# Attention block with a gated output: projections and transposes in 64-row pairs, masks ahead of the products, the rotary bias on ScalarE

## The chip, the cores and the metric

The kernel runs on one core of one Trainium2 chip. The metric is the time of one execution on the device in microseconds (us); lower is better. The engines are named as the profile names them: PE is TensorE (matmuls and transposes; PEld is its loading of weights), DVE is VectorE, ACT is ScalarE, POOL is GpSimd, SP is SyncE, which here only issues transfers.

## The reference

The input x is (4, 512, 256): 4 batches of 512 tokens. There are 16 heads of 16 channels. `scale` is 1/4.

```python
xn = _layernorm(x, axis=-1)
qkv = xn @ Wqkv.T + bqkv                    # q, k, v; to 16 heads
q = _rope(q); k = _rope(k)                  # x * cos + x_rot * sin
att = jnp.einsum('bhqd,bhkd->bhqk', q, k) * scale
att = jax.nn.softmax(jnp.where(causal, att, -jnp.inf), axis=-1)
y = jnp.einsum('bhqk,bhkd->bhqd', att, v)
s = y.transpose(0, 2, 1, 3).reshape(b, t, c) @ Wo.T + bo
mixed = jnp.einsum('btd,rde->bte', xn, factors) / math.sqrt(rank) + bias
x = x + s * _silu(mixed)
```

## The kernel before

**Precision.** The projections keep close to float32 by splitting each operand into a rounded high part and the low rest, and by adding three products (high·high, high·low, low·high). With a contraction over 256 channels, in two halves `k`, one output tile takes six matmuls (`products`). The pair "ScalarE writes the high part, VectorE subtracts it to get the low part" recurs after each transpose.

**Steps.** All work is a list of steps `(kind, batch, number)`, and each engine walks the list and does its own share:
- `turn_x` transposes the normalised x (two steps per batch, four 128x128 transposes each). `project_qk` (four per batch) gives 128 rows of q or k, `project_vg` (four per batch) v and the gate for 128 tokens, `project_o` (two per batch) the output projection. `sum_factors` adds the 8 factor matrices once, at the start.
- The rotary embedding works on "units" of 8 heads. `project_qk` on VectorE reads the projection from PSUM twice, once times cos, once times sin (L803, L805), the bias added in the same instruction. `rotate` adds the crossed halves, `high` and `low` split the result, and `stack` copies it by DMA into `stack_q` and `stack_k`, where a head has 64 partitions: the even head of a pair on partitions 0 to 63, the odd one on 64 to 127.
- `maxima` computes q·k for the row maxima (L519) and VectorE reduces them (L830); `shift` transposes the maxima (L640), and they are put into two spare rows of `stack_q`, so that `scores` (L548) come out with the maximum subtracted. ScalarE takes their exponential (L942). `values` multiplies the probabilities by v (L482), `take_o` copies the result, `turn_o` transposes it (L674), `turn_y` transposes y (L679).

**Rows of the array.** `maxima` and `scores` come in pairs of PSUM banks, one bank for the even, one for the odd head. Their matmuls contract over 62 or 64 partitions, alternately the lower and the upper half of the array. The causal masks are added by bf16 matmuls from the identity (L500), also on 64 rows, behind the products of the pair; for the entries in `JOINED` two pairs of products come first, and then both sets of masks. Projections, transposes and `values` contract over all 128 partitions.

**Order and buffers.** `CHAINS`, `ATTENTION`, `MAXIMA`, `VALUES_AT` and `END` are tables of due times, and `plan()` sorts them into one order for all engines. PSUM's 8 banks are handed out in turn in the order of the steps (`ring_place`), one bank to a step. TensorE waits for a bank until the step that held it 8 places earlier has been read (`taken`).

## Time and profile before

| | |
|---|---|
| median of 3 runs | 223.49 us |
| the three runs | 221.63, 223.49, 223.69 us |
| span of the profiled execution | 221.5 us |
| PE, DVE, ACT, POOL busy in it | 209.9, 165.8, 137.1, 112.8 us |

The profiled execution's span, from its first to its last instruction, is 0.1 us below the lowest of the three timed runs; its time is not listed apart from those. An engine's busy time is the union of its instructions. The end of a matmul in the records is modelled, so the start of one to the start of the next tells more than its duration.

### The profile page before, as it was taken

Reading aid. Unit: us, or ns where it says so; the run is one execution under the profiler, and the core shown is the slowest. Engines: PE = TensorE matmul, PEld = TensorE weight load, DVE = VectorE, ACT = ScalarE, POOL = GpSimd, SP = SyncE. Lnnn points to the kernel's source line nnn. Section 1 sums busy time; section 2 is a strip of 40 time slices with the busy share of each in tenths; the row PEclk is TensorE's granted clock in tenths of the full one; section 3 lists DMA queues with packets and bytes.
Section 4 is the critical chain, followed back from the end, with each engine's and each line's share of the span. In section 5 each row is a group of like instructions: output and inputs, shape, how many; then the busy total and the mean of one; then the engine's idle time right before and its main releaser. Section 6 shows DMA issues by size and latency. Waiting matters only on the chain.

```text
span 221.5 us, 5568 instructions
## 1 busy us (share of the span) xinstructions
PE 209.9 (95%) x2193; PEld 141.4 (64%) x2193; DVE 165.8 (75%) x271; ACT 137.1 (62%) x268; POOL 112.8 (51%) x104
## 2 busy tenths in 40 slices
PE   6999998988999999999999999999999999999992
PEld 2478866656657556676875576658757565585571
DVE  7469659969999896976995779769965996832053
ACT  2242280295766584985447996992269568969940
POOL 7783969793480610450679500442770029249902
PEclk9999999999999999999999999999999999999997
DMA  5995815216100440161045400026145000002002
GB/s 174 350 357 187 191 65 198 73 57 202 37 0 9 154 133 1 37 205 53 4 143 186 156 3 6 3 76 205 60 153 182 0 9 3 3 9 95 3 0 95
DMA packets 15789, 21.46 MB, mean 97 GB/s; under 512 B 2068, under 2 KB 9236, under 8 KB 15764
## 3 DMA queue, kind: packets, MB, share of 16 engines
q1 hardware_dynamic: 15248, 20.06, 27.4%
q0 software_dynamic: 192, 0.52, 1.0%
q10 hardware_dynamic: 324, 0.52, 0.7%
q8 instruction: 17, 0.28, 0.6%
q14 instruction: 8, 0.07, 0.1%
HBM read 6.16 MB, written 2.10 MB: 37 GB/s over the span
## 4 chain that ended last, share of the span: by engine, by line
PE 70%; DVE 19%; POOL 3%; issue 3%; ACT 2%; DMA 1%; ACTq 0%; DVEq 0%; POOLq 0%
PE ring_ps L482 15%; DVE rowmax L830 12%; PE ring_ps L548 10%; PE ring_ps L519 9%; PE ring_ps L605 8%; PE ring_ps L624 6%; PE ring_ps L492 5%; PE ring_ps L500 5%; PE ring_ps L568 4%; PE ring_ps L674 3%; PE ring_ps L640 2%; DVE rowmax L837 2%; PE ring_ps L679 1%; DMA stack_k<-parts 1%; DVE by_sin L805 1%
## 5 line engine op out<-in xcount | busy, mean ns | idle before, releaser
L830 DVE TENSOR_REDUCE rowmax<-ring_ps 128x2 f32<-128x768 f32 (+3 forms) x100 | 85.7, 906 | 16.2 <-PE ring_ps L500 15.8
L942 ACT ACTIVATE probs<-ring_ps 128x512 f32<-128x512 f32 x160 | 83.6, 611 | 22.3 <-PE ring_ps L500 11.1
L519 PE MATMUL ring_ps<-stack_k,stack_q 62*128 62x512 f32 (+3 forms) x256 | 37.0, 354 | 2.6 <-DVE rowmax L830 1.5
L482 PE MATMUL ring_ps<-probs,vaug 128*17 128x256 f32 (+3 forms) x528 | 37.8, 426 | 0.0
L548 PE MATMUL ring_ps<-stack_q,stack_k 64*128 64x128 f32 (+3 forms) x256 | 36.3, 353 | 0.8 <-DVE rowmax L830 0.4
L500 PE MATMUL ring_ps<-ident_bf,masks 64*128 64x128 bf16 (+1 forms) x640 | 36.4, 210 | 0.0
L712 POOL TENSOR_TENSOR parts<-parts 128x1024 fp32r<-128x1024 f32 x7 | 16.7, 2382 | 26.8 <-ACT parts L913 26.8
L519 PEld LDWEIGHTS ring_ps<-stack_k,stack_q 62*128 62x128 f32 x256 | 20.9, 186 | 12.1 <-issue 5.5
L482 PEld LDWEIGHTS ring_ps<-probs,vaug 128*17 128x17 f32 x528 | 13.9, 97 | 20.8 <-issue 15.8
L548 PEld LDWEIGHTS ring_ps<-stack_q,stack_k 64*128 64x128 f32 x256 | 20.7, 186 | 8.1 <-issue 5.7
L624 PE MATMUL ring_ps<-wvg_sb,xnT 128*128 128x512 f32 x96 | 25.1, 405 | 0.0
L500 PEld LDWEIGHTS ring_ps<-ident_bf,masks 64*128 64x128 bf16 x640 | 17.7, 95 | 10.4 <-issue 6.2
L605 PE MATMUL ring_ps<-xnT,wqk_sb 128*128 128x512 f32 x84 | 22.0, 406 | 0.7 <-DVE xnT L740 0.7
L1047 POOL TENSOR_TENSOR vaug<-vaug,bias_sb 128x512 f32<-128x512 f32 x8 | 9.4, 1191 | 23.4 <-ACT gate L924 23.4
L624 PEld LDWEIGHTS ring_ps<-wvg_sb,xnT 128*128 128x128 f32 x96 | 17.3, 188 | 4.2
L1071 POOL TENSOR_TENSOR result<-result,gate 128x512 f32<-128x512 f32 x6 | 7.7, 1284 | 21.6 <-DVE result L868 21.6
L707 POOL TENSOR_TENSOR parts<-parts,by_sin 128x512 f32<-128x512 f32 x7 | 9.0, 1286 | 18.3 <-DVE by_sin L805 18.3
L605 PEld LDWEIGHTS ring_ps<-xnT,wqk_sb 128*128 128x128 f32 x84 | 15.1, 188 | 4.2 <-DVE xnT L740 0.8
L923 ACT ACTIVATE vaug<-ring_ps 128x256 f32<-128x256 f32 x16 | 6.1, 383 | 18.5 <-PE ring_ps L624 15.3
L837 DVE TENSOR_REDUCE rowmax<-ring_ps 128x1 f32<-128x512 f32 (+3 forms) x24 | 12.0, 550 | 7.0 <-PE ring_ps L500 7.0
L966 ACT ACTIVATE oT<-ring_ps 128x512 f32<-128x512 f32 x15 | 9.0, 601 | 9.1 <-PE ring_ps L482 9.1
L492 PE MATMUL ring_ps<-wo_sb,yT 128*128 128x256 f32 x96 | 13.9, 291 | 0.2 <-DVE yT L760 0.2
(95 smaller groups left out, 279.3 us busy)
## 6 DMA issues: line engine op xcount, KB each, us to landing
stack_q<-parts SPq DMA_DIRECT2D x48, 128.0 KB, 2.6
stack_k<-parts SPq DMA_DIRECT2D x42, 128.0 KB, 2.6
probs<-factors SPq DMA_DIRECT2D x2, 1024.0 KB, 9.0
out<-result SPq DMA_DIRECT2D x8, 256.0 KB, 2.1
xbuf<-x SPq DMA_DIRECT2D x3, 512.0 KB, 8.3
xbuf<-x SPq DMA_DIRECT2D x2, 256.0 KB, 2.9
probs<-wqk SPq DMA_DIRECT2D x2, 256.0 KB, 4.4
stack_k<-parts POOLq DMA_DIRECT2D x4, 128.0 KB, 3.6
```

The lines of the kernel that those rows point to most:

```text
L482: mm = pe.matmul(ps[32 * s:32 * s + HD + 1, first:end], vaug[:, b % 2, j, h, :], probs[:, slot, col + first - j * P:col + end - j * P], st ...
L492: mm = pe.matmul(ps[:, s * C:(s + 1) * C], yT[:, a, k, t * P:(t + 1) * P], wo_sb[:, m, k, :], start=(k == 0 and n == 0 and s == 0), stop=( ...
L500: return pe.matmul(diagonal[:, :, half * ROWS:(half + 1) * ROWS], masks[rows, of_maxima, half, :], own, start=False, stop=(half == 1))
L519: pe.matmul(ps[:, col:col + (tile + 1) * P], qk[b % 2][0][rows, h // SIDES, tile * P:(tile + 1) * P], qk[b % 2][1][rows, h // SIDES, 0:(ti ...
L548: pe.matmul(ps[:, col:col + T - j * P], qk[b % 2][1][side(h), h // SIDES, j * P:(j + 1) * P], qk[b % 2][0][side(h), h // SIDES, j * P:T], ...
L605: mm = pe.matmul(ps[:, :], wqk_sb[:, a, k, i * P:(i + 1) * P], xnT[:, m, k, :], start=(n == 0), stop=(n == len(products) - 1))
L624: mm = pe.matmul(ps[:, :], xnT[:, a, k, i * P:(i + 1) * P], wvg_sb[:, m, k, :], start=(n == 0), stop=(n == len(products) - 1))
L712: eng.tensor_tensor(parts[:, i, 1], rotated[i], parts[:, i, 0].bitcast(F32), ALU.subtract).then_inc(rotary_signal(kind, b, i), 1)
L830: taking = dve.tensor_reduce(of_both, keys, AX_X, ALU.max)
L837: taking = dve.tensor_reduce(found[:, column:column + many], keys, AX_X, ALU.max)
L942: act.activation(probs[:, chunk % PROB_SLOTS, :], ps[:, :], ACT.Exp, scale=float(HD) ** -0.5).then_inc(taken[kind], 1)
L1047: last = pool.tensor_tensor(v, v, bias_v.unsqueeze(1).broadcast_to([P, QT, H // 2, HD]), ALU.add)
```

## The change

**64-row matmuls.** `half_products` does two projection tiles at once, in two banks. In the first turn bank 0 takes the contraction over partitions 0 to 63 and bank 1 that over 64 to 127; in the second turn they swap. Each of the 12 full-height matmuls of two tiles so becomes two matmuls of 64 rows, and the two of a pair stand on different halves of the array. The first turn is a step of its own (`begin_qk`, `begin_vg`, `begin_o`), the second keeps the old name and waits on `s_halves` until the first has left the array. `turn_tiles` transposes in the same way: each 128x128 transpose becomes two of 64 rows, into two banks. `values`, `sum_factors`, the transposes of batch 0's x and of the last y, and the last `project_o` stay at 128 rows.

**Masks first.** In every pair of `maxima` or `scores` the masks now start the bank and the products are added; for a joined entry both sets of masks come first and then both sets of products.

**Rotary bias.** For all units but the first of batch 0, ScalarE reads the projection once and adds the bias (`biased`), VectorE multiplies by cos (`by_cos`, 1024 columns from SBUF), and GpSimd by sin, just before its two rotate instructions.

**Start.** The first half of the factors is loaded right behind batch 0's x, ahead of the q and k weights, and summed before `turn_x`; the second half is summed between the two q and k units. 20 instead of 24 and 2 instead of 5 matmuls warm TensorE up.

**Bias of v.** GpSimd no longer adds it to v. `bias_o`, six matmuls once, adds its product with Wo to the output bias.

**Order.** Each engine has its own written order (`ORDERS`), with the bank of each step in `FIRST_BANKS`; a projection pair, a transpose and an attention pair hold two neighbouring banks each.

```diff
-WARM_UP = 24
-KEEP_WARM = 5
+WARM_UP = 20
+KEEP_WARM = 2
 MAX_CHUNKS = 10
 EXP_CHUNKS = 10
 FILLS = 4
 EARLY_FILLS = 3
-REPEAT = (1, 1, 1, 1)
...
             for half in range(2):
                 tiles = slice(half * QT // 2, (half + 1) * QT // 2)
                 sp.dma_start(xbuf[:, 0, tiles], x_v[0, :, tiles]).then_inc(s_first_x[half], 16)
+            load_factors(sp, 0)
             raw = wqk.rearrange("(k p) n -> p k n", p=P)
             for u in range(UNITS):
                 sp.dma_start(raw_qk[:, :, 2 * P * u:2 * P * (u + 1)], raw[:, :, 2 * P * u:2 * P * (u + 1)]
@@ -437,13 +505,12 @@
             sp.dma_start(cos_t[:], cos).then_inc(s_tables, 16)
             sp.dma_start(sin_t[:], sin).then_inc(s_tables, 16)
             sp.dma_start(bqk_sb[:], bqk).then_inc(s_tables, 16)
-            for k in range(KC):
-                sp.dma_start(fac[:, k], factors[:, k * P:(k + 1) * P, :].rearrange("r p e -> p r e")
-                             ).then_inc(s_fac[k], 16)
+            load_factors(sp, 1)
             sp.dma_start(raw_v, wv.rearrange("(k p) n -> p k n", p=P)).then_inc(s_wv, 16)
             sp.dma_start(raw_o, wo.rearrange("(k p) n -> p k n", p=P)).then_inc(s_wo, 16)
             sp.dma_start(bias_sb[:], bias_rows).then_inc(s_bias, 16)
-            for kind, b, i in steps:
+            sp.dma_start(bias_v[:], bv).then_inc(s_bias, 16)
+            for kind, b, i in orders["sync"]:
...
+        def half_products(pe, banks, turn, operands):
+
+
+
+            last = []
+            for n, at in enumerate(operands):
+                last = []
+                for which, (bank, (lhs, rhs, columns)) in enumerate(zip(banks, at)):
+                    rows = side(which + turn)
+                    last.append(pe.matmul(bank[:, columns], lhs[rows], rhs[rows], start=(turn == 0 and n == 0),
+                                          stop=(turn == 1 and n == len(operands) - 1)))
+            return last
+
+        def first_turn_done(pe, last, step):
+
+            for mm in last:
+                halves[0] += 1
+                mm.then_inc(s_halves, 1)
+            halved_at[step] = halves[0]
+
+        def turn_tiles(pe, banks, tiles, column):
+
+
+            for tile, at in zip(tiles, column):
+                for n, bank in enumerate(banks):
+                    mm = pe.transpose(bank[0:math.prod(tile.shape[1:]), at * ROWS:(at + 1) * ROWS], tile[side(n)],
+                                      ident[side(n), side(n)])
+            return mm
...
             own = ident_bf[rows, rows].unsqueeze(1).broadcast_to([ROWS, diagonal.shape[1], ROWS])
             return pe.matmul(diagonal[:, :, half * ROWS:(half + 1) * ROWS], masks[rows, of_maxima, half, :], own,
-                             start=False, stop=(half == 1))
-
-        def maxima_products(pe, step):
+                             start=(half == 0), stop=(half == 1))
...
+                elif kind == "begin_qk":
+                    wait_two_banks(pe, ("project_qk", b, i))
+                    if b == 0:
                         pe.wait_ge(s_split, count("split", 0, i // 2))
                     pe.wait_ge(taken["turn_x"], count("turn_x", b, KC - 1))
-                    for n, (k, (a, m)) in enumerate(products):
-                        mm = pe.matmul(ps[:, :], wqk_sb[:, a, k, i * P:(i + 1) * P], xnT[:, m, k, :],
-                                       start=(n == 0), stop=(n == len(products) - 1))
-                    mm.then_inc(done_pe[kind], 1)
+                    first_turn_done(pe, half_products(pe, both_banks(("project_qk", b, i)), 0,
+                                                      qk_operands(b, i, products)), ("project_qk", b, i))
+                elif kind == "project_qk" and i % 2:
+                    pe.wait_ge(s_halves, halved_at[(kind, b, i - 1)])
+                    for mm in half_products(pe, both_banks((kind, b, i - 1)), 1, qk_operands(b, i - 1, products)):
+                        mm.then_inc(done_pe[kind], 1)
...
-                    for k in range(KC):
-                        pe.wait_ge(s_fac[k], 16)
-                        for r in range(RANK):
-                            mm = pe.matmul(ps[:, k * C:(k + 1) * C], ident[:], fac[:, k, r, :],
-                                           start=(k == 0 and r == 0), stop=(k == KC - 1 and r == RANK - 1))
+                    pe.wait_ge(s_fac[i], 16)
+                    for r in range(RANK):
+                        mm = pe.matmul(ps[:, 0:C], ident[:], fac[:, i, r, :], start=(r == 0), stop=(r == RANK - 1))
                     mm.then_inc(done_pe[kind], 1)
...
-                    both = {"maxima": maxima_products, "scores": score_products}[kind](pe, step)
+                    products_of = {"maxima": maxima_products, "scores": score_products}
+                    both = banks_of[kind](pe, step)
+                    mask_of[kind](pe, both)
                     if step in joined:
                         second = joined[step]
-                        both_second = {"maxima": maxima_products, "scores": score_products}[second[0]](pe, second)
-                    mask_of[kind](pe, both).then_inc(done_pe[kind], 2)
+                        both_second = banks_of[second[0]](pe, second)
+                        mask_of[second[0]](pe, both_second)
+                    products_of[kind](pe, step, both).then_inc(done_pe[kind], 2)
                     if step in joined:
-                        mask_of[second[0]](pe, both_second).then_inc(done_pe[second[0]], 2)
+                        products_of[second[0]](pe, second, both_second).then_inc(done_pe[second[0]], 2)
...
-                eng.wait_ge(taken["project_qk"], count("project_qk", b, 2 * i + 1))
+                eng.wait_ge(*qk_taken(b, 2 * i + 1))
+                if (b, i) in BY_SCALAR:
+                    n = biased_units.index((b, i)) + 1
+                    before = of_units.index((b, i))
+                    if before:
+                        wait_rotary(eng, "rotate", *of_units[before - 1])
+                    eng.tensor_tensor(by_sin[:], biased[i], sin_t[:].unsqueeze(1).broadcast_to([P, 2, T]), ALU.mult
+                                      ).then_inc(s_by_sin, 1)
+                    eng.wait_ge(s_by_sin, n)
+                    eng.wait_ge(s_by_cos, n)
                 eng.tensor_tensor(rotated[i][:, 0, :], rotated[i][:, 0, :], by_sin[:, 1, :], ALU.subtract)
                 eng.tensor_tensor(rotated[i][:, 1, :], rotated[i][:, 1, :], by_sin[:, 0, :], ALU.add
...
+                elif kind == "project_qk" and (b, i // 2) not in BY_SCALAR:
+                    if projected.index((b, i)) == 0:
                         dve.wait_ge(s_tables, 48)
-                    dve.wait_ge(done_pe[kind], n)
-                    if n > 2 and i % 2 == 0:
-                        old_b, old_i = projected[n - 2]
-                        wait_rotary(dve, "rotate", old_b, old_i // 2)
+                    dve.wait_ge(done_pe[kind], count(kind, b, i))
...
+                elif kind == "by_cos":
+                    dve.wait_ge(*qk_taken(b, 2 * i + 1))
+                    dve.tensor_tensor(rotated[i], biased[i], cos_t[:].unsqueeze(1).broadcast_to([P, 2, T]), ALU.mult
+                                      ).then_inc(s_by_cos, 1)
...
+                elif kind == "project_qk" and (b, i // 2) in BY_SCALAR:
+                    act.wait_ge(done_pe[kind], count(kind, b, i))
+                    n = biased_units.index((b, i // 2))
+                    if n == 0:
+                        act.wait_ge(s_tables, 48)
+                    if b > 0 and i % 2 == 0:
+                        wait_stack(act, b - 1, i // 2)
+                    act.activation(biased[i // 2][:, i % 2, :], ps[:, :], ACT.Identity, bias=bqk_sb[:, i:i + 1], scale=1.0
+                                   ).then_inc(s_biased, 1)
...
+                elif kind == "split_bias":
+                    pool.wait_ge(s_bias, 16 * 2)
+                    wide = bias_v[:].unsqueeze(2).broadcast_to([P, KC, P])
+                    pool.tensor_copy(bias_v_split[:, 0], wide).then_inc(s_bias_split, 1)
+                    pool.wait_ge(s_bias_split, 1)
+                    pool.tensor_tensor(bias_v_split[:, 1], wide, bias_v_split[:, 0].bitcast(F32), ALU.subtract
+                                       ).then_inc(s_bias_split, 1)
                 elif kind == "bias_vg":
                     if b == 0:
-                        pool.wait_ge(s_bias, 16)
+                        pool.wait_ge(s_bias, 16 * 2)
                     pool.wait_ge(taken["project_vg"], count("project_vg", b, QT - 1))
-                    for h in range(2):
-                        heads = slice(h * H // 2, (h + 1) * H // 2)
-                        bias_v = bias_sb[:, 0:C].rearrange("p (h d) -> p h d", h=H)[:, heads]
-                        v = vaug[:, b % 2, :, heads, 0:HD]
-                        last = pool.tensor_tensor(v, v, bias_v.unsqueeze(1).broadcast_to([P, QT, H // 2, HD]), ALU.add)
-                    last.then_inc(s_values, 1)
-                    bias_g = bias_sb[:, C:2 * C].unsqueeze(1).broadcast_to([P, QT, C])
+                    bias_g = bias_sb[:, 0:C].unsqueeze(1).broadcast_to([P, QT, C])
                     pool.tensor_tensor(gate[:, b % 2], gate[:, b % 2], bias_g, ALU.add).then_inc(s_gate_z, 1)
```

TensorE's order in batch 2's q and k projections, `project_qk 2 2` and `2 3`. L605 is a projection, L679 `turn_y`, L519 maxima, L548 scores, L500 masks. Before:

```order
L500 MATMUL ring_ps<-ident_bf,masks 128x2x64 x4
L605 MATMUL ring_ps<-xnT,wqk_sb 128x512 x6
L548 MATMUL ring_ps<-stack_q,stack_k 128x256 x4
L519 MATMUL ring_ps<-stack_k,stack_q 128x512 x2
L500 MATMUL ring_ps<-ident_bf,masks 128x2x64 x4
L500 MATMUL ring_ps<-ident_bf,masks 128x64 x4
L605 MATMUL ring_ps<-xnT,wqk_sb 128x512 x6
L679 MATMUL ring_ps<-ident,y 128x128 x4
L519 MATMUL ring_ps<-stack_k,stack_q 128x384 x2
L519 MATMUL ring_ps<-stack_k,stack_q 128x128 x2
L500 MATMUL ring_ps<-ident_bf,masks 128x2x64 x4
```

The same place now. L546 is a projection's 64-row turn (12 matmuls, 6 pairs), L562 a 64-row transpose, L621 masks, L643 maxima, L675 scores:

```order
L562 MATMUL ring_ps<-ident,rowmax 8x64 x8
L546 MATMUL ring_ps<-xnT,wqk_sb 128x512 x12
L621 MATMUL ring_ps<-ident_bf,masks 128x64 x4
L621 MATMUL ring_ps<-ident_bf,masks 128x2x64 x4
L643 MATMUL ring_ps<-stack_k,stack_q 128x512 x2
L675 MATMUL ring_ps<-stack_q,stack_k 128x384 x2
L675 MATMUL ring_ps<-stack_q,stack_k 128x128 x2
L562 MATMUL ring_ps<-ident,oT 128x64 x8
L546 MATMUL ring_ps<-xnT,wqk_sb 128x512 x12
L621 MATMUL ring_ps<-ident_bf,masks 128x64 x4
L643 MATMUL ring_ps<-stack_k,stack_q 128x512 x2
```

Two full-height projections of 6 became four turns of 12 in all (two of them further on), and the masks stand ahead of their products.

VectorE's order between the maxima of batch 0's first heads and its `first_shift` (L844). L803 and L805 are the rotary products, L740 is `turn_x`. Before:

```order
L830 TENSOR_REDUCE rowmax<-ring_ps 128x2 x4
L830 TENSOR_REDUCE rowmax<-ring_ps 128x4
L803 SCALAR_TENSOR_TENSOR parts<-ring_ps,bqk_sb,cos_t 128x512
L805 SCALAR_TENSOR_TENSOR by_sin<-ring_ps,bqk_sb,sin_t 128x512
L803 SCALAR_TENSOR_TENSOR parts<-ring_ps,bqk_sb,cos_t 128x512
L805 SCALAR_TENSOR_TENSOR by_sin<-ring_ps,bqk_sb,sin_t 128x512
L844 SCALAR_TENSOR_TENSOR shift<-ring_ps,shift 4x512
L830 TENSOR_REDUCE rowmax<-ring_ps 128x2 x6
```

Now L923 is `turn_x`, L996 `by_cos`, L1018 the reductions, L1026 the shift; `turn_x` of batch 1 stands ahead of the first reduction:

```order
L1018 TENSOR_REDUCE rowmax<-ring_ps 128x2 x6
L1018 TENSOR_REDUCE rowmax<-ring_ps 128x4
L1018 TENSOR_REDUCE rowmax<-ring_ps 128x2
L1026 TENSOR_TENSOR shift<-ring_ps,shift 4x512
L1018 TENSOR_REDUCE rowmax<-ring_ps 128x2 x5
L996 TENSOR_TENSOR parts<-parts,cos_t 128x1024
L1018 TENSOR_REDUCE rowmax<-ring_ps 128x4
```

Four instructions that read PSUM became one that reads SBUF, and it stands behind four more pairs of maxima.

TensorE's order at the start. L615 sums the factors, L581 is `turn_x`, L590 to L605 are `project_qk`, L624 `project_vg`. Before:

```order
L568 MATMUL ring_ps<-ident_bf 128x512 x24
L610 MATMUL ring_ps<-ident_bf 128x512 x5
L581 MATMUL ring_ps<-ident,xn 128x128 x8
L590 MATMUL ring_ps<-xnT,wqk_sb 128x512 x4
L594 MATMUL ring_ps<-xnT,wqk_sb 128x512 x2
L597 MATMUL ring_ps<-xnT,wqk_sb 128x512 x2
L594 MATMUL ring_ps<-xnT,wqk_sb 128x512 x2
L597 MATMUL ring_ps<-xnT,wqk_sb 128x512 x2
L615 MATMUL ring_ps<-probs,ident 128x256 x16
L605 MATMUL ring_ps<-xnT,wqk_sb 128x512 x12
L624 MATMUL ring_ps<-wvg_sb,xnT 128x512 x24
L519 MATMUL ring_ps<-stack_k,stack_q 128x512 x2
```

Now L752 sums the factors, L709 is `turn_x` of batch 0, L731 and L546 are projections, L562 is `turn_x` of batch 1, L834 `bias_o`:

```order
L695 MATMUL ring_ps<-ident_bf 128x512 x20
L748 MATMUL ring_ps<-ident_bf 128x512 x2
L752 MATMUL ring_ps<-probs,ident 128x256 x8
L709 MATMUL ring_ps<-ident,xn 128x128 x8
L731 MATMUL ring_ps<-xnT,wqk_sb 128x512 x12
L546 MATMUL ring_ps<-xnT,wqk_sb 128x512 x24
L752 MATMUL ring_ps<-probs,ident 128x256 x8
L546 MATMUL ring_ps<-xnT,wqk_sb 128x512 x12
L546 MATMUL ring_ps<-wvg_sb,xnT 128x512 x48
L562 MATMUL ring_ps<-ident,xn 128x64 x16
L834 MATMUL ring_ps<-wo_sb,yT 128x256 x6
L621 MATMUL ring_ps<-ident_bf,masks 128x64 x8
```

Half of the factors moved ahead of `turn_x`, and `turn_x` of batch 1 and `bias_o` ahead of the first products of attention.

## Rows read from the trace of the kernel before

**Rows 1.** Page, part 1: busy us, share of the span, instructions of each engine.

```profile
PE 209.9 (95%) x2193; PEld 141.4 (64%) x2193; DVE 165.8 (75%) x271; ACT 137.1 (62%) x268; POOL 112.8 (51%) x104
```

**Rows 2.** Busy us (and instructions) of each engine in two stretches.

```profile
31.00:64.00 33.00, 30.50 (x295) 21.07 (x296) 30.38 (x40) 17.40 (x37) 24.18 (x19) 1.00 0.30 98
64.00:100.00 36.00, 34.92 (x426) 22.86 (x426) 30.85 (x49) 27.15 (x51) 12.30 (x8) 1.00 0.25 85
```

**Rows 3.** Timeline of TensorE, 80 to 106 us: start, us, engine, line, operation.

```profile
84.13 0.50 PE L519 MATMUL ring_ps<-stack_k,stack_q 62*128 62x512 f32 x2
84.47 0.40 PE L548 MATMUL ring_ps<-stack_q,stack_k 64*128 64x512 f32 x2
84.71 0.29 PE L500 MATMUL ring_ps<-ident_bf,masks 64*128 64x64 bf16 x8
...
85.37 0.60 PE L674 MATMUL ring_ps<-ident,oT 128*128 128x128 f32 x4
85.90 0.51 PE L548 MATMUL ring_ps<-stack_q,stack_k 64*128 64x384 f32 x4
86.25 0.28 PE L500 MATMUL ring_ps<-ident_bf,masks 64*128 64x128 bf16 x4
86.46 1.65 PE L605 MATMUL ring_ps<-xnT,wqk_sb 128*128 128x512 f32 x6
...
91.26 0.29 PE L500 MATMUL ring_ps<-ident_bf,masks 64*128 64x128 bf16 x4
91.36 0.71 PE L548 MATMUL ring_ps<-stack_q,stack_k 64*128 64x512 f32 x6
91.90 0.35 PE L500 MATMUL ring_ps<-ident_bf,masks 64*128 64x64 bf16 x8
```

**Rows 4.** Chain that ended last, in order of time: start, us, what.

```profile
38.49 1.39 PE ring_ps L624 x6
...
85.53 0.44 PE ring_ps L674 x4
...
110.36 1.59 PE ring_ps L624 x6
...
148.40 0.58 PE ring_ps L674 x4
```

**Rows 5.** Groups by form: VectorE, ScalarE and GpSimd, busy us and mean ns.

```profile
L803 DVE SCALAR_TENSOR_TENSOR parts<-ring_ps,bqk_sb,cos_t 128x512 f32<-128x512 f32 x16 | 11.9, 744 | 1.1 <-PE ring_ps L597 0.6 <-PE ring_ps L605 0.3
L805 DVE SCALAR_TENSOR_TENSOR by_sin<-ring_ps,bqk_sb,sin_t 128x512 f32<-128x512 f32 x16 | 11.8, 740 | 0.0
...
L712 DVE TENSOR_TENSOR parts<-parts 128x1024 fp32r<-128x1024 f32 x1 | 1.2, 1191 | 0.0
...
L892 ACT ACTIVATE xnT<-ring_ps 128x512 fp32r<-128x512 f32 x8 | 4.5, 605 | 3.3 <-PE ring_ps L581 3.3
...
L712 POOL TENSOR_TENSOR parts<-parts 128x1024 fp32r<-128x1024 f32 x7 | 16.7, 2382 | 26.8 <-ACT parts L913 26.8
```

**Rows 6.** Timeline of the start: the factors, and the first products of attention.

```profile
1.88 8.06 PE L568 MATMUL ring_ps<-ident_bf 128*128 128x512 bf16 x24 [1.88 <-POOL ident_bf L997]
...
10.86 1.04 PE L581 MATMUL ring_ps<-ident,xn 128*128 128x128 f32 x8
...
15.26 7.07 PE L615 MATMUL ring_ps<-probs,ident 128*128 128x256 f32 x32
...
31.10 0.49 PE L519 MATMUL ring_ps<-stack_k,stack_q 62*128 62x512 f32 x2 [0.44 <-DMA stack_k<-parts]
...
31.79 2.36 DVE L830 TENSOR_REDUCE rowmax<-ring_ps 128x2 f32<-128x1024 f32 x2 [2.43 <-PE ring_ps L500]
```

**Rows 7.** Timeline of the DMA queue of SyncE: the last transfers for batch 1, unit 0.

```profile
53.88 1.18 SPq L419 DMA_DIRECT2D stack_k<-parts  x2
```

**Rows 8.** Page, part 6: transfers of stack_k, KB each, median us to landing.

```profile
stack_k<-parts SPq DMA_DIRECT2D x42, 128.0 KB, 2.6
```

**Rows 9.** Chain that ended last: first products of batch 1.

```profile
64.93 0.49 PE ring_ps L519 x2
```

608 lines of the change are left out of this document (365 added, 243 removed).

## Prediction

> **What bounds the kernel now.** First the busy times: TensorE 95%, VectorE 75%, ScalarE 62%, GpSimd 51% [rows 1]. Then the same by stretch, because an average hides who leads: from 31 to 64 us VectorE is busy 30.4 of 33 us and TensorE waits 2.5 us; from 64 to 100 us TensorE is busy 34.9 of 36 us, VectorE 30.9 [rows 2]. So VectorE leads while batch 0's maxima run, and TensorE leads from there to the last `values`. The question for a change on TensorE is then what its 95% consist of, and that stands in the timeline, read from start to start, since ends are modelled [rows 3, 4].
>
> **Price of a visit to 128 rows.** Four masks before other 64-row work take 0.10 us (91.26 to 91.36), before a projection 0.21 (86.25 to 86.46): the projection starts 0.11 late [rows 3]. Its six matmuls take 1.39 us when 128-row work stands on both sides (38.49) and 1.59 between 64-row stages (110.36): 0.20 more, for the exposed first load and the gap at the end [rows 4]. Four transposes take 0.44 us between their like, 0.53 when 64-row work follows (85.37 to 85.90), 0.58 when it also precedes: 0.14 [rows 3, 4]. And the first 64-row pair behind a visit needs 0.34 us (84.13 to 84.47) where the next like it needs 0.24: 0.10 [rows 3]. Together a projection's visit costs 0.11 + 0.20 + 0.10 = 0.41 us, a transpose's 0.11 + 0.14 + 0.10 = 0.35, and one of `values` 0.30, if its end costs the 0.09 that the transposes show alone.
>
> There is one price inside 64-row work too. Products behind masks: pairs of 512, 384 and 128 columns take 0.54 us (91.36 to 91.90), where 0.24 for 512 gives 0.48. Each passage from masks to products costs 0.06 us [rows 3].
>
> **The change, part by part.**
>
> *TensorE, before.* Counted in its order between the first products of attention and the end, 61 times a 128-row stage starts behind masks (20 projections, 27 transposes, 14 `values`), and it comes back as often: 20 x 0.41 + 27 x 0.35 + 14 x 0.30 = 21.9 us. 61 attention blocks follow masks directly: 61 x 0.06 = 3.7. Sum 25.6 us.
>
> *TensorE, after.* Only `values` (16), and `bias_o` in that stretch's start, still go to 128 rows: 17 x 0.30 = 5.1 us. As the masks are first everywhere, each of the 139 blocks passes from masks to products: 139 x 0.06 = 8.3. 46 times a 64-row projection or transpose follows 64-row products; where the last of these has 128 columns, its load is exposed by as much as a product's behind masks, so I take half of 0.06 for each: 1.4. Sum 14.8 us. The difference is **-10.8 us**.
>
> *The pairs themselves.* Two projection tiles take 12 pairs of 64-row matmuls instead of 12 full ones. A pair of 512 columns takes 0.24 us, a full one 1.39/6 = 0.232 [rows 3, 4]; 192 pairs by 0.007 are **+1.3 us** (bounds 0 and +3, the reading error of 0.01 either way). The maxima's transposes have 8 columns to load and could halve, as 64 columns stream instead of 128: 9 x 0.22 = 2.0 at best, nothing at worst; I take **-1.5**, since a pair starts together in every 64-row row. The other transposes stay, bounded by loading 128 columns.
>
> *Waits on the second turn* are covered: in all but the first unit another block of at least 0.24 us stands between the turns. If that cover were gone, one costs about 0.3 us.
>
> *VectorE.* A unit costs it four instructions of 0.74 us before, one of the kind of L712 (1.19 us for 1024 columns) now [rows 5]. Seven units: 7 x (4 x 0.74 - 1.19) = 12.4 us less, of 165.8. ScalarE gets 14 x 0.6 = 8.5 us, GpSimd 7 x 2.38 = 16.7 us and loses the additions to v [rows 5]. Neither leads anywhere now, and ScalarE would stand at 146 us, GpSimd near 120.
>
> *The start.* The warm-up sheds 7 matmuls (24 take 8.06 us, the later ones less than the mean of 0.34: I take 1.5 us in all), but half the factors, 3.5 of the 7.07 us at 15.26, now precede `turn_x` at 10.86 [rows 6], which puts it near 12.8. From there TensorE has the same work to 31 us, in which `turn_x` of batch 1 and `bias_o` (0.9 us with its visit) now come ahead of the first product of attention: that starts near 31.9 instead of 31.10, with 1.1 us of transposes already done, so TensorE is 0.3 us ahead. VectorE is behind: it must take `turn_x` 1 before its first reduction, which starts near 33.9 instead of 31.79 [rows 6], of which 1.2 us is only moved; **0.9 us** later in effect. The first unit's projection is then done near 17.7, 2.5 us later than the end at 15.26 [rows 6]; VectorE's 4 x 0.74, the rotation and both splits bring its last transfer to about 26 and its landing to 29, hidden under `project_vg`.
>
> *31 to 66 us.* VectorE loses two units, 8 x 0.74 = 5.9 us, and gains two `by_cos`, 2.4. So this stretch gives 5.9 - 2.4 - 0.9 = 2.6 us, about the fifth of 10.8 that TensorE saves in it: the two stay balanced, and its 2.5 us of waits stay too.
>
> *Buffers.* Before, a batch's steps took 104 banks, singly where they could. Now they take 57 neighbouring pairs, 114 banks, and a projection holds its pair from the first turn to the last read. A shorter TensorE also stands closer to its readers. The trace has no such case; its bounds are none, and 6 us, if each of the 160 attention pairs waits 0.04 us on average. I take **+2 us**.
>
> **The sum** on the profiled span, for TensorE's path: -10.8 + 1.3 - 1.5 - 0.3 + 2.0 = -9.3, rounded to **-9 us**: 221.5 to 212.5. The tail is as before. The profiled span lies 2 us under the median of the runs, so the forecast against the median is 223.5 - 9 = **214.5 us**.
>
> **Rivals.**
>
> *More comes back (209 us, 0.12).* If the new orders also take out the waits of both stretches (2.5 us from 31 to 64, and about as much after it), nothing is left but the work. For it: VectorE has 12.4 us less. Against: it starts 0.9 us later.
>
> *A matmul costs its own start (222 us, 0.07).* The change adds 264 projection matmuls and 148 transposes, 412. If each cost a start of its own, the price is that of the eight masks that pass from 84.71 to the next stage in 0.22 us, of which 0.11 is the late start: 0.014 to 0.028 us each, 6 to 11 us in all [rows 3]. Against it: two products of 512 columns leave 0.24 us later together, so the second costs next to nothing. The Trainium skill (TensorEngine Tiling, Performance Considerations) speaks for it: each matmul has about 60 cycles of overhead, the same for 1 and for 60 columns. By that the estimate would be 412 x 25 ns at 2.4 GHz, 10 us, and the gain would be gone; the pairs of this trace do not bear it out.
>
> *The longer rotary chain is late (217.5 us, 0.09).* A unit now passes ScalarE (2 x 0.6), GpSimd's product by sin (2.38) and VectorE, which starts 0.9 late: 4.5 us more for batch 1's first unit [rows 5]. Its transfers are issued by 53.88 + 1.2 and land 2.6 later, at 57.7, and TensorE needs them at 64.93, 62.3 after the change [rows 7 to 9]: 62.2 against 62.3. Each microsecond more is lost once for the whole kernel; another GpSimd instruction of 2.4 us ahead of it, with a wait, would cost 3.
>
> *Slower: banks (226 us, 0.09).* A pair is free only when both banks are read, a reduction of 1024 columns takes VectorE 1.2 us (two take 2.36), and the projections hold two of four pairs at times [rows 6]. Without any wait the sum is -11.3 us. This decides from 0.07 us of wait for each of 160 attention pairs, which eats it; at 0.09, 14.4 - 11.3 makes it 3 us slower. What speaks for it is that VectorE is 86% busy where TensorE leads [rows 2]; against it, that TensorE today waits no more than 1.1 us of 36 there, with reads of the same length.
>
> **How the numbers follow.** Forecast 0.63 (211 to 218 us), more 0.12, own start 0.07, rotary 0.09, banks 0.09. A measurement of this kernel can tell about 1% from no change (2.2 us). Faster by over 1%: 0.63 + 0.12 + 0.09 + half of 0.07 = 0.87; within 1%: 0.05; slower: 0.08. The range of 207.5 to 221.5 leaves out the banks, half of "own start", and the edges.
>
> **What would show it.** In the changed profile TensorE's six pairs of a turn take 1.4 to 1.45 us with no late start behind masks; shift transposes take near 0.25 us; VectorE is busy near 153 us, ScalarE 146; `turn_x` starts near 12.8 us, the first product of attention near 31.9, the first reduction near 33.9, and batch 0's last reduction ends near 62. I am wrong if the pairs' partners start one after the other, if waits of TensorE on VectorE or ScalarE grow past 6 us between 64 and 200 us, or if TensorE waits on a `stack` transfer at batch 1.

## The result, and the profile after

The changed kernel takes 225.5 us (median of 9 runs, 224.7 to 228.5) against 223.1 us for the kernel before in the same session (221.6 to 223.9): the ratio is 1.0106, with a 95% interval of 1.0069 to 1.0144. Forecast were 214.5 us and a range up to 221.5. It is about 1% slower where I expected 4% faster. (Runs that were disturbed from start to end, here two of the nine, at 228.1 and 228.5 us, are left out of every ratio and kept in every median.)

The profiled execution has a span of 223.0 us, 1.5 more than before. First its busy times, which answer to [rows 1]:

```profile
PE 198.7 (89%) x2604; PEld 135.6 (61%) x2604; DVE 163.8 (73%) x257; ACT 144.8 (65%) x283; POOL 123.6 (55%) x105
...
PE 42%; ACT 21%; DVE 16%; issue 8%; POOL 5%; DMA 4%; ACTq 1%; SPq 0%; DVEq 0%; POOLq 0%
```

TensorE works 11.2 us less (209.9 before). So the saving that the change was read for is there, and in sum it is as large as forecast. The second line, the engines' shares of the chain that ended last, tells what became of it: TensorE holds only 42% of the chain, ScalarE 21%. Before it was

```profile
PE 70%; DVE 19%; POOL 3%; issue 3%; ACT 2%; DMA 1%; ACTq 0%; DVEq 0%; POOLq 0%
```

The windows say where; they answer to [rows 2], and the last row covers the rest of the kernel up to the tail (columns: length, then busy us and instructions of PE, PEld, DVE, ACT, POOL, granted clock, DMA share, GB/s):

```profile
31.00:64.00 33.00, 28.03 (x358) 20.58 (x358) 28.73 (x39) 22.21 (x47) 26.21 (x17) 1.00 0.32 101
64.00:100.00 36.00, 33.17 (x489) 20.80 (x482) 30.01 (x42) 27.29 (x52) 19.29 (x12) 1.00 0.23 75
...
64.00:200.00 136.00, 125.64 (x1862) 84.57 (x1854) 106.49 (x159) 97.94 (x192) 67.31 (x42) 1.00 0.23 75
```

The same long stretch of the kernel before:

```profile
64.00:200.00 136.00, 133.80 (x1578) 89.96 (x1578) 107.48 (x168) 95.53 (x185) 54.62 (x40) 1.00 0.22 73
```

Time in which TensorE is not busy, before and after, is then 31 to 64 us: 2.5 and 5.0; 64 to 200: 2.2 and 10.4; the first 31 us: 2.6 and 3.3; the rest 4.4 and 5.6 (from the windows 0 to 31 and 200 to the end). Together 11.6 and 24.3, that is **12.7 us more waiting against 11.2 less work**.

What TensorE waits for is told by the weight loads, which wait ahead of the matmuls (from 31 to 215 us: us in total, times, longest). The kernel after:

```profile
PEld ring_ps L621 <- ACT probs L1144: 7.3, 21, 0.7
PEld ring_ps L621 <- DVE rowmax L1018: 5.8, 14, 1.5
...
PEld ring_ps L562 <- DVE rowmax L1018: 2.5, 6, 0.8
```

and before:

```profile
PEld ring_ps L519 <- DVE rowmax L830: 2.6, 7, 0.6
...
PEld ring_ps L519 <- ACT probs L942: 1.7, 5, 0.6
...
PEld ring_ps L548 <- DVE rowmax L830: 0.8, 2, 0.5
```

L621 is the first mask of a pair of banks. So most of the new waits are for a bank that ScalarE's exponentials or VectorE's maxima have not released. L562 is different: there it transposes the maxima, and waits for the maxima themselves.

**TensorE's own work** in the turns and transposes went as read from [rows 3, 4]. The timeline of TensorE in the same part of the kernel:

```profile
84.06 0.40 PE L675 MATMUL ring_ps<-stack_q,stack_k 64*128 64x384 f32 x4
84.30 0.41 PE L562 MATMUL ring_ps<-ident,oT 64*128 64x64 f32 x8
84.52 1.64 PE L546 MATMUL ring_ps<-xnT,wqk_sb 64*128 64x512 f32 x12
86.00 0.24 PE L621 MATMUL ring_ps<-ident_bf,masks 64*128 64x64 bf16 x4
86.07 0.48 PE L643 MATMUL ring_ps<-stack_k,stack_q 62*128 62x512 f32 x2
86.38 1.56 PE L546 MATMUL ring_ps<-xnT,wqk_sb 64*128 64x512 f32 x12
87.78 0.34 PE L621 MATMUL ring_ps<-ident_bf,masks 64*128 64x64 bf16 x8
```

Start to start, eight half transposes take 0.22 us (84.30 to 84.52), a turn of six pairs 1.40 to 1.48 (86.38 to 87.78, 84.52 to 86.00), and the products start 0.07 us after the masks. The late start behind masks, the longer six matmuls and the slow first pair of a visit to 128 rows [rows 3, 4] do not show around these turns. In the chain the turn is `PE ring_ps L546 x12`:

```profile
82.31 1.45 PE ring_ps L546 x12
```

**The other engines' groups by form**, which answer to [rows 5]:

```profile
L996 DVE TENSOR_TENSOR parts<-parts,cos_t 128x1024 f32<-128x1024 f32 x7 | 13.6, 1943 | 0.0
...
L876 POOL TENSOR_TENSOR by_sin<-parts,sin_t 128x1024 f32<-128x1024 f32 x7 | 18.7, 2677 | 23.3 <-ACT parts L1109 23.2
...
L1109 ACT ACTIVATE parts<-ring_ps,bqk_sb 128x512 f32<-128x512 f32 x14 | 8.9, 683 | 3.7 <-issue 2.7 <-PE ring_ps L546 0.9
```

`by_cos` (L996) takes 1943 ns in the mean; I had priced it at 1191. VectorE saves 2 us instead of 12. The reason stands in the timeline: GpSimd's product with the sines begins a moment earlier and VectorE's ends only 1.1 us after it (87.54 + 2.39 = 89.93; 87.83 + 3.19 = 91.02), as if it had been held until then, and TensorE waits a microsecond for the maxima that are queued behind it:

```profile
87.54 2.39 POOL L876 TENSOR_TENSOR by_sin<-parts,sin_t 128x1024 f32<-128x1024 f32 x1 [12.56 <-ACT parts L1109]
...
87.83 3.19 DVE L996 TENSOR_TENSOR parts<-parts,cos_t 128x1024 f32<-128x1024 f32 x1
...
92.36 0.23 PE L621 MATMUL ring_ps<-ident_bf,masks 64*128 64x64 bf16 x4 [1.02 <-DVE rowmax L1018]
```

**The start**, which answers to [rows 6]:

```profile
5.97 0.95 POOL L489 MEMSET stack_q<- 128x1024 f32 x1
...
6.86 0.95 POOL L489 MEMSET stack_k<- 128x1024 f32 x1
...
7.90 0.20 POOL L1228 TENSOR_SCALAR rstd<-moments 128x4 f32<-128x4 f32 x1
...
9.81 2.20 DVE L967 TENSOR_SCALAR xn<-xbuf,rstd,centre 128x256 f32<-128x256 f32 x2 [3.00 <-POOL centre L1231]
...
10.51 0.63 ACT L1098 ACTIVATE wqk_sb<-probs 128x512 fp32r<-128x512 f32 x1 [8.18 <-DMA probs<-wqk]
...
13.34 0.93 PE L709 MATMUL ring_ps<-ident,xn 128*128 128x128 f32 x7
...
33.85 0.71 PE L643 MATMUL ring_ps<-stack_k,stack_q 62*128 62x512 f32 x4
...
35.94 1.22 DVE L1018 TENSOR_REDUCE rowmax<-ring_ps 128x2 f32<-128x1024 f32 x1
```

Two fills now stand ahead of `rstd` on GpSimd, and ScalarE waits for weights that come behind a megabyte of factors in SyncE's queue. The first product of attention starts at 33.85 (forecast 31.9, before 31.10), the first reduction at 35.94 (33.9; 31.79).

At batch 1, the rows that answer to [rows 7 to 9] are

```profile
61.22 2.54 SPq L482 DMA_DIRECT2D stack_k<-parts  x2
...
67.78 0.50 PE L643 MATMUL ring_ps<-stack_k,stack_q 62*128 62x512 f32 x2
```

SyncE issues unit 0's last transfers by 63.8 us, and by the median of `stack_k`, 2.6 as before, they land at 66.4, 4 us after my 62.2; TensorE comes for them at 67.72 with no wait on a transfer. What came late there was VectorE's low part of `turn_x`, which waited 2.04 us for ScalarE (at 66.29, behind exponentials). Batch 0's maxima end at 63.1 us, 2.8 earlier than before; batch 1's start at 68.5, 2.7 later.

### The profile page after: what moved, and what is told of

Same layout as the page of the kernel before. It is cut to its first block, busy times and chain, and to the rows that moved or that the text cites. A ratio compares the mean times of both kernels' runs of the same rounds, so it can differ in the third digit from the quotient of the medians.

```text
span 223.0 us, 6320 instructions
## 1 busy us (share of the span) xinstructions
PE 198.7 (89%) x2604; PEld 135.6 (61%) x2604; DVE 163.8 (73%) x257; ACT 144.8 (65%) x283; POOL 123.6 (55%) x105
## 4 chain that ended last, share of the span: by engine, by line
PE 42%; ACT 21%; DVE 16%; issue 8%; POOL 5%; DMA 4%; ACTq 1%; SPq 0%; DVEq 0%; POOLq 0%
PE ring_ps L546 13%; ACT probs L1144 12%; PE ring_ps L603 10%; DVE rowmax L1018 8%; PE ring_ps L643 5%; PE ring_ps L621 4%; PE ring_ps L675 4%; DVE parts L996 4%; DMA probs<-factors 4%; PE ring_ps L562 2%; PE ring_ps L752 2%; ACT xn L1093 2%; PE ring_ps L613 2%; ACT gate L1126 2%; ACT vaug L1125 1%
## 5 line engine op out<-in xcount | busy, mean ns | idle before, releaser
L1018 DVE TENSOR_REDUCE rowmax<-ring_ps 128x2 f32<-128x1024 f32 (+3 forms) x112 | 96.3, 910 | 13.0 <-PE ring_ps L643 12.1
L621 PE MATMUL ring_ps<-ident_bf,masks 64*128 64x128 bf16 (+1 forms) x640 | 39.9, 210 | 9.2 <-DVE rowmax L1018 4.3
L621 PEld LDWEIGHTS ring_ps<-ident_bf,masks 64*128 64x128 bf16 x640 | 19.1, 94 | 31.7 <-issue 11.8
L675 PE MATMUL ring_ps<-stack_q,stack_k 64*128 64x128 f32 (+3 forms) x256 | 37.0, 354 | 0.0
L643 PE MATMUL ring_ps<-stack_k,stack_q 62*128 62x512 f32 (+3 forms) x256 | 36.2, 351 | 0.0
L876 POOL TENSOR_TENSOR by_sin<-parts,sin_t 128x1024 f32<-128x1024 f32 x7 | 18.7, 2677 | 23.3 <-ACT parts L1109 23.2
L546 PE MATMUL ring_ps<-wvg_sb,xnT 64*128 64x512 f32 x192 | 24.9, 396 | 2.3 <-DVE xnT L923 1.2
L546 PE MATMUL ring_ps<-xnT,wqk_sb 64*128 64x512 f32 x180 | 24.3, 401 | 0.4 <-DVE rowmax L1018 0.3
L546 PEld LDWEIGHTS ring_ps<-wvg_sb,xnT 64*128 64x128 f32 x192 | 18.5, 185 | 5.2 <-DVE xnT L923 1.4
L675 PEld LDWEIGHTS ring_ps<-stack_q,stack_k 64*128 64x128 f32 x256 | 21.0, 187 | 0.1
L1262 POOL TENSOR_TENSOR gate<-gate,bias_sb 128x1024 f32<-128x1024 f32 x4 | 9.5, 2382 | 20.2 <-ACT gate L1126 20.2
L643 PEld LDWEIGHTS ring_ps<-stack_k,stack_q 62*128 62x128 f32 x256 | 20.6, 187 | 0.0
L546 PEld LDWEIGHTS ring_ps<-xnT,wqk_sb 64*128 64x128 f32 x180 | 16.9, 185 | 3.4 <-PE ring_ps L731 0.5
L1115 ACT ACTIVATE parts<-parts 128x1024 fp32r<-128x1024 f32 x8 | 8.7, 1084 | 11.8 <-DVE parts L881 5.6
L996 DVE TENSOR_TENSOR parts<-parts,cos_t 128x1024 f32<-128x1024 f32 x7 | 13.6, 1943 | 0.0
L1037 DVE RECIPROCAL rden<-ring_ps 128x16 f32<-128x16 f32 x15 | 3.7, 250 | 11.8 <-PE ring_ps L562 11.8
```

The lines of the kernel that those rows point to most:

```text
L546: last.append(pe.matmul(bank[:, columns], lhs[rows], rhs[rows], start=(turn == 0 and n == 0), stop=(turn == 1 and n == len(operands) - 1)))
L621: return pe.matmul(diagonal[:, :, half * ROWS:(half + 1) * ROWS], masks[rows, of_maxima, half, :], own, start=(half == 0), stop=(half == 1))
L643: mm = pe.matmul(ps[:, col:col + (tile + 1) * P], qk[b % 2][0][rows, h // SIDES, tile * P:(tile + 1) * P], qk[b % 2][1][rows, h // SIDES, ...
L675: mm = pe.matmul(ps[:, col:col + T - j * P], qk[b % 2][1][side(h), h // SIDES, j * P:(j + 1) * P], qk[b % 2][0][side(h), h // SIDES, j * P ...
L876: eng.tensor_tensor(by_sin[:], biased[i], sin_t[:].unsqueeze(1).broadcast_to([P, 2, T]), ALU.mult).then_inc(s_by_sin, 1)
L996: dve.tensor_tensor(rotated[i], biased[i], cos_t[:].unsqueeze(1).broadcast_to([P, 2, T]), ALU.mult).then_inc(s_by_cos, 1)
```

## The experiments

The ratios are to the kernel before, run beside each kernel; 0.01 is 2.2 us. "Waits, 64 to 200" is 136 us less TensorE's busy time there; in the kernels that end far from 223 us, and in those that leave work out, other work falls into that stretch, and the number is left out. "PE busy" is TensorE's busy time in the profiled execution.

```
kernel             us      ratio   95% interval     PE busy   waits, 64 to 200
before             223.1   1                        209.9      2.2
changed            225.5   1.0106  1.0069 1.0144    198.7     10.4
e1_cos_first       228.8   1.0228  1.0176 1.0279    199.2     11.6
e2_start_pool      226.3   1.0162  1.0131 1.0194    200.1     10.2
e3_masks_last      226.3   1.0170  1.0132 1.0208    199.9      9.5
e4_full_rows       227.7   1.0218  1.0181 1.0255    204.7      7.8
e5_start           225.9   1.0129  1.0094 1.0164    200.6     11.1
e12_single_turns   228.6   1.0250  1.0218 1.0281    205.1      9.3
e10_vector_rotary  239.9   1.0660  1.0585 1.0735    204.0
e11_vector_start   237.4   1.0637  1.0594 1.0681    205.1
e6_half_exp        222.8   0.9962  0.9922 1.0002    196.0
e7_half_max        224.0   1.0050  1.0022 1.0077    197.6
e8_half_pool       223.6   0.9997  0.9966 1.0029    199.0
e9_all_half        214.8   0.9628  0.9588 0.9668    192.9
b1_masks_first     221.0   0.9899  0.9867 0.9932    206.3      2.0
b2_rotary          237.6   1.0635  1.0600 1.0671    212.9
b3_halves          262.0   1.1741  1.1691 1.1791    217.4
b6_grouped         222.9   1.0005  0.9979 1.0030    206.3      4.7
b7_two_places      225.0   1.0076  1.0048 1.0104    208.6      3.9
b8_all_joined      223.4   1.0019  0.9996 1.0041    206.9      4.0
```

The e kernels start from the changed kernel, the b kernels from the kernel before.

### VectorE's product behind GpSimd's

```diff
+ eng.wait_ge(s_by_cos, n)
  eng.tensor_tensor(by_sin[:], biased[i], sin_t..., ALU.mult).then_inc(s_by_sin, 1)
  eng.wait_ge(s_by_sin, n)
- eng.wait_ge(s_by_cos, n)
```

> The changed kernel with one wait moved: GpSimd waits for VectorE's product with the cosines before it begins its own with the sines, instead of after. Theory A (the loss is on VectorE: by_cos takes 1.94 us in the mean where it takes 1.2 alone, because it is held while GpSimd's by_sin runs, and TensorE then waits for VectorE's reductions at 91.1, 141.5 and 143.7 us): by_cos comes to 1.2 us each, VectorE's busy time from 163.8 to about 159 us, the waits at those three places shrink, and the time falls by 2 to 4 us against the changed kernel, to 221.5 to 223.5. Theory B (the loss is at the start, where the first product of attention comes at 33.9 us instead of 31.1): the first product stays at 33.9 and the time within 0.7 us of the changed kernel's 225.5. Theory C (the loss is TensorE's own: pairs of banks held through two turns, masks ahead of products): also no change.

VectorE's part came true: `by_cos` takes 1311 ns in the mean and VectorE is busy 159.3 us, 4.5 less. The wait of 1.14 us at 143.1 is gone. But the kernel is 1.2% slower than the changed one, not faster. The timelines around batch 3's first unit show who got the bill, first the changed kernel:

```profile
138.83 3.05 DVE L996 TENSOR_TENSOR parts<-parts,cos_t 128x1024 f32<-128x1024 f32 x1
...
143.13 0.23 PE L621 MATMUL ring_ps<-ident_bf,masks 64*128 64x64 bf16 x4 [1.14 <-DVE rowmax L1018]
...
144.55 1.06 ACT L1115 ACTIVATE parts<-parts 128x1024 fp32r<-128x1024 f32 x1 [2.11 <-POOL parts L881]
...
149.90 1.32 PE L546 MATMUL ring_ps<-wo_sb,yT 64*128 64x256 f32 x18 [0.75 <-DVE yT L923]
```

then this one:

```profile
138.97 1.22 DVE L996 TENSOR_TENSOR parts<-parts,cos_t 128x1024 f32<-128x1024 f32 x1
...
140.36 2.38 POOL L877 TENSOR_TENSOR by_sin<-parts,sin_t 128x1024 f32<-128x1024 f32 x1 [8.13 <-DVE parts L996]
...
145.38 1.06 ACT L1115 ACTIVATE parts<-parts 128x1024 fp32r<-128x1024 f32 x1 [2.79 <-POOL parts L881]
...
149.85 1.41 PE L546 MATMUL ring_ps<-wo_sb,yT 64*128 64x256 f32 x19 [1.53 <-DVE yT L923]
```

GpSimd finishes 0.8 us later, ScalarE stands 2.79 us in `high` instead of 2.11 with exponentials and `turn_y` queued behind it, and TensorE waits 1.53 us instead of 0.75 for the `turn_y` of batch 1. The wait has changed its owner. From 138 to 152 us TensorE waits no longer in all than it did in the changed kernel, so this place does not hold what was lost; where that arises is not shown. Theory A fell as far as this repair can tell: VectorE's time came back and no time came of it. What 1.2 us for `by_cos` would bring with GpSimd not delayed, no run shows.

### The start

```diff
  "gpsimd":
- fill 0 0, rstd 0 0, fill 0 1, turn_x 0 0, split_bias 0 0, ...
+ rstd 0 0, turn_x 0 0, fill 0 0-1, split_bias 0 0, ...
```

> The changed kernel with GpSimd's first steps in the order of the kernel before: the reciprocal deviation (rstd) first, then the fills of batch 0's stack, then batch 1's. Theory B: rstd starts at 6.0 instead of 7.9 us, the two normalised tiles on VectorE take 0.4 us each instead of 1.9 and 0.4, and what is left of the late start is the weights' landing at about 10.4 us, for which ScalarE waits ahead of its normalising, so the first product comes 0.3 to 1.9 us earlier and the time falls by about as much, to 223.6 to 225.2. Theories A and C: the start may move, but VectorE and TensorE give it back later, time within 0.3 us of 225.5.

`rstd` is early again, yet the first reduction starts at 35.7 instead of 35.9 us, since ScalarE still waits for the weights ahead of normalising. The time is 0.6% above the changed kernel's, with intervals that overlap: no gain. The run after it undoes the rest of the start (with 22 and 5 matmuls to warm TensorE up, and the steps of VectorE that belong to it):

```diff
  (SyncE)   weights of q and k, tables, then both factors
  "tensor":
- keep_warm, sum_factors 0 0, turn_x 0 0-1, begin_qk 0 0, project_qk 0 1, begin_qk 0 2
+ turn_x 0 0-1, keep_warm, begin_qk 0 0, project_qk 0 1, sum_factors 0 0, begin_qk 0 2
  "scalar":
- split 0 0, normalise 0 0, split 0 1, split_gate 0 0, turn_x 0 0-1, split 0 2-3
+ normalise 0 0, split 0 0, turn_x 0 0-1, split 0 1-3
```

> The changed kernel with the whole start in the order of the kernel before: the factors are loaded after the weights of queries and keys, ScalarE normalises before it splits, the sums of the factors come after the first projection, GpSimd's fills after rstd. Theory B (start): the first product of attention at about 31 us instead of 33.9, the first reduction near 33 instead of 35.9, and the time falls by 2 to 3 us to about 223. Theory D (after moving the waits one by one none of GpSimd's, VectorE's or the start's shares moved the time: something later in the chain sets the pace, so that gained time turns into waits): the first product comes as early, but the time stays within 1 us of the changed kernel's 225.5.

The first reduction comes at 34.6 (expected near 33), batch 0's maxima end at 61.8 and batch 1's at 110.4, 1.2 to 1.3 us earlier than in the changed kernel. The time is 225.9 us all the same (1.0129 against 1.0106). Of the 4.1 us by which the first reduction is late, 1.3 lie in the order of the start, and they are gone by the end. In the profiled execution they are gone after this place, its windows from 120 to 132 us:

```profile
120.00:124.00 4.00, 2.94 (x42) 1.75 (x40) 3.96 (x9) 2.73 (x6) 2.61 (x5) 1.00 0.01 2
124.00:128.00 4.00, 2.44 (x40) 2.13 (x40) 1.93 (x4) 4.00 (x9) 1.32 (x1) 0.83 0.01 4
128.00:132.00 4.00, 4.00 (x48) 1.53 (x46) 2.96 (x8) 2.51 (x5) 3.35 (x2) 0.74 0.00 0
```

ScalarE has exponentials, four normalisations and the tanh, and is busy all of 124 to 128; TensorE is busy 5.4 us of the first 8, and its granted clock falls: 0.83 and 0.74 in the mean of two windows, part of each at the lower of its two levels. Batch 2's maxima end at 157.4, 0.7 later than in the changed kernel. All six timed runs have mean granted clocks of 0.981 to 0.989, against 0.980 to 0.998 in the changed kernel, so part of what the start gave may have gone to the clock.

### Parts undone on the changed kernel

Masks behind the products:

```diff
- mask_of[kind](pe, both)
  products_of[kind](pe, step, both)
+ mask_of[kind](pe, both).then_inc(done_pe[kind], 2)
```

> The changed kernel with the masks behind the products in every bank, as in the kernel before; all else as changed. Theories A and B: the order within a bank is worth little: within 1 us of 225.5. Theory C: the masks first make the engine pay, and the time falls by 2 us or more. The forecast counted 61 entries from masks to products at 0.06 us (3.7 us) against 139 entries now at 0.06 and 46 at 0.03 (9.7 us), which by itself would make masks last 1 to 6 us faster in TensorE's busy time here too, unless a drain comes back at the entries from 128 rows.

226.3 us, 0.6% more, with intervals that overlap: masks last bring nothing back, so Theory C has no support here. TensorE is busy 1.2 us longer, not shorter.

Projections on 128 rows, bank after bank:

```diff
  for n, at in enumerate(operands):
-     two matmuls of 64 rows, one in each bank; the other halves in the second turn
+     one matmul of 128 rows in banks[turn]
```

> The changed kernel with each projection on all 128 rows again, one bank after the other, at the places in TensorE's order where its two turns on 64 rows stood (the very first one excepted, and the first two value projections in the order bank, bank). Theories A and B (TensorE's saving is real and its waits come from elsewhere): TensorE's busy time rises by about 37 visits to 128 rows at 0.3 to 0.41 us each, 11 to 15 us less 1.3 for the pairs, and the time by 5 to 12 us, to 231 to 237. Theory C (two banks held for two turns cost more than the switches): the waits of TensorE fall as much as its busy time rises, and the time stays at 223 to 227.

TensorE is busy 6.0 us longer and the time rises by 2.5 us (1.1%): both less than expected (10 to 14 and 5 to 12). By the order of its instructions TensorE goes to 128 rows 48 times instead of 18, 30 more and not 37, and even for 30 that is 0.24 us each with the pairs' 1.3, not 0.41. TensorE's busy time is worth about 40% of itself here; its waits from 64 to 200 us fall by 2.6.

Transposes of `shift` and `turn_o` on 128 rows in one bank:

```diff
- wait_two_banks(pe, step); turn_tiles(pe, both_banks(step), [...], range(QT))
+ wait_bank(pe, step)
+ for t in range(QT): pe.transpose(ps[:, t * P:(t + 1) * P], oT[:, t * P:(t + 1) * P], ident[:])
```

> The changed kernel with the transposes of shift and turn_o on 128 rows and in one bank each, as in the kernel before (the last group's excepted); the second bank is no longer waited for. TensorE gets 24 visits to 128 rows back, by this trace 0.2 to 0.35 us each: busy time from 198.7 up by 5 to 8 us. If banks are what TensorE waits for (Theory F: transposes and projections that each take two banks leave fewer ahead), its waits fall by more than half of that and the time is within 2 us of the changed kernel's 225.5. If not, the time rises by 4 to 8 us, to 229.5 to 233.5.

Busy time +6.4, time +3.2 us (1.4%): between the two expectations. Half of the work comes back as time, and from 64 to 200 us the waits fall only by 1.1, so fewer banks for these transposes don't by themselves remove the waits of the changed kernel.

The rotary part:

```diff
- BY_SCALAR = tuple((b, u) ... if (b, u) != (0, 0))
+ BY_SCALAR = ()      # four VectorE operations for a unit, right after its projection
```

> The changed kernel with one part undone: bias, cosines and sines of queries and keys again on VectorE from PSUM, four operations of 0.74 us for a unit, at the first place in VectorE's order after the projection; no bias on ScalarE, no by_cos, no by_sin. If the rotary part is what makes the changed kernel slower (alone, in the kernel before, it cost 14 us): 1 to 5 us faster than the changed kernel's 225.5, so 220.5 to 224.5, VectorE's busy time 163.8 + 7 x (2.97 - 1.94) = about 171 us. If the rotary part only pays with this order, which was made for it (Theory E: what costs 14 us in the one is a wait at a place that the other order doesn't have): 1 to 6 us slower, 226.5 to 231.5.

> The kernel of the run before it with the start in the order of the kernel before as well. Alone the start brought nothing on the changed kernel (225.9 against 225.5, with TensorE's granted clock 0.984 in the mean). If rotary and start are the two losses and add: 1 to 3 us faster than the run with the rotary part alone. If not: within 0.7 us of it.

By the ratios the time is 5.5% above the changed kernel's, and with the start undone as well 5.3%: the two intervals overlap, so the start again shows no gain. The waits of TensorE in the second of them show where the time goes (us in total, times, longest; 7.6 in the first):

```profile
PE ring_ps L626 <- DVE by_sin L998: 7.5, 5, 3.0
```

Projections' banks stay taken until VectorE has come to them behind its maxima; in the changed kernel ScalarE released them. This order of steps was written for the early release.

### Parts done alone on the kernel before

```diff
+ masks of both banks, then the products, start=False
- products, then the masks of both banks
```

> The kernel before with one part of the change: in each bank of maxima and scores the masks come first. By the forecast's terms this alone costs 61 entries more at 0.03 to 0.06 us and may save drains at entries from 128 rows: TensorE's busy time from 209.9 to 208 to 216 us. Theory C (the order within the bank is part of the loss): 1 us slower or more. Theory D (the parts are each worth little, because time saved or lost on one engine turns mostly into waits of another): within 0.7 us of the kernel before.

**221.0 us, 1.0% faster than before**, in which TensorE is busy 206.3 us, 3.6 less. It beats both kernels. My terms would have made it slower (more passages from masks to products at 0.06 us each), and even the 208 to 216 us that I expected of TensorE's busy time were too many. Why masks first are cheaper for TensorE is not shown.

```diff
+ ScalarE: biased = projection + bias; VectorE, at the rotate step: rotated = biased * cos
+ GpSimd: by_sin = biased * sin, then the two additions
- VectorE: four operations from PSUM
```

> The kernel before with one part of the change: the bias of queries and keys on ScalarE, the product with the cosines on VectorE from SBUF, the product with the sines on GpSimd, for all but the first unit. By the forecast VectorE's busy time falls by 12 us and the time with it; by what the changed kernel showed (by_cos at 1.94 us while GpSimd works) it falls by 4 to 8 us only. Theory A' (the rotary part gains on VectorE but delays the units' stacks): time between 1 us faster and 2 us slower. If this part is what makes the changed kernel slower: 2 us slower or more.

237.6 us, 6.4% slower than before, although VectorE is busy 4.4 us less. ScalarE's waits for the rotation are (us in total, times, longest) first the kernel before's, then this one's:

```profile
ACT parts L913 <- POOL parts L708: 3.6, 2, 3.1
```

```profile
ACT parts L934 <- POOL parts L720: 16.2, 5, 5.7
```

`high` stands in ScalarE's queue where the rotation used to be ready; GpSimd has the product with the sines, 2.4 us, ahead of it now, and the exponentials stand behind. So both crossings, old order with the new rotary part and new order with the old one, cost 5 to 6%.

```diff
+ half_products: both banks, 64 rows, first turn ahead of the attention pair before project_* i+1
- project_* i and i+1 on 128 rows, each in its place
```

> The kernel before with one part of the change: its projections in two turns on 64 rows, two banks at a time (the first one excepted, and the first turn moved to just ahead of the second where they lay apart); transposes, masks and the rotary steps as before. TensorE's busy time should fall by 17 visits at 0.41 us and rise by 1.3, so by 4 to 6 us net. If TensorE's saving is time, the kernel is 3 to 5 us faster than before. Theory D: a third of it, 0 to 2 us. Theory C (two banks held through both turns): as slow as before or slower.

262 us, and TensorE is busy 7.5 us longer, not shorter. Steps had to be moved, and two banks are held from one turn to the next; which of the two costs the time is not shown. This says nothing on 64 rows by themselves, only that they could not be put into this order in this way.

```diff
+ eight projections and transposes moved next to another visit to 128 rows
```

> The kernel before with the masks first (alone 220.98 us, 1.0% faster than before) and eight projections or transposes moved by one or two steps so that they stand next to another visit to 128 rows in TensorE's order. By the price of a visit (0.35 to 0.41 us) TensorE's busy time falls by up to 3.2 us more, from 206.3 to about 203.5. If TensorE's busy time is the time in this order (its waits after 31 us are about 6 us), the kernel takes 218 to 219.5 us; if the moves turn into waits for banks, as when the projections stood in pairs of turns (262 us), 221 us or more.

222.9 us, 1.06% above b1: eight visits fewer (53 instead of 61), the same busy time, 206.3 where 203.5 was expected, and 2.7 us more waits from 64 to 200 us. The saved switches were not time, and not busy time either.

### What sets the pace: less work for the others

Each of these kernels leaves out half of the columns in the steps named, for one engine, and the last one for all three.

```diff
- act.activation(probs[...], ps[:, :], Exp)            + ps[:, 0:T // 2] from the 16th bank on
- keys = ring[..., col:col + many * width]             + col:col + many * width:2
- GpSimd: all columns of a step                        + the first half
```

> The changed kernel with ScalarE's exponentials over half of each bank's columns from the 16th bank on (the other half keeps old values: the output is not the reference's); ScalarE's busy time falls by about 30 us. It measures how far ScalarE sets the pace. If it is what TensorE waits for (the chain of work gives ScalarE 21%), the time falls by 6 to 12 us, in the last 30 us above all; if VectorE or the start sets the pace, by 2 to 4 us, in the last stage alone.

> The changed kernel with VectorE's maxima over every second column (the output is not the reference's); VectorE's busy time falls by some 40 us. If VectorE sets the pace of the stretch from 36 to 193 us (Theory A), the time falls by 5 to 10 us; if TensorE's own work and ScalarE set it, by under 3 us, since gains of VectorE turn into its own waits.

> The changed kernel with GpSimd's products with the sines, rotations, low parts, gate bias and result steps over half of their columns (batch 0's first unit excepted; the output is not the reference's); GpSimd's busy time falls by about 40 us. If the longer rotary chain (by_sin moved to GpSimd, bias to ScalarE) delays stacks and so the batches, the time falls by 3 us or more, and the gap between the maxima of batches 0 and 1 (63.1 to 68.5 us) closes; by_cos on VectorE falls to about 1.4 us too. If it is hidden, the time falls by 1 us or less.

> The changed kernel with all three of the reductions of work at once: half columns for ScalarE's exponentials (from the 16th bank on), for VectorE's maxima and for GpSimd's steps (the output is not the reference's). One by one they brought 2.8, 1.5 and 2.0 us. If the waits of TensorE come from these engines jointly (Theory D), together they bring more than the sum: 9 to 14 us, with TensorE's waits after 31 us down from about 20 to under 10 us. If the waits are TensorE's own (places where it waits for its own products to come round, as between the two turns or from a transpose to the next product), they bring 6 us or less.

Against the changed kernel they bring 3.2, 1.3 and 2.4 us for 27, 43 and 34 us of work; all three together 10.7 (4.8%), more than the 6.9 of the sum. No engine alone sets the pace; each wait that is removed shows the next engine's, which is what the moved wait of the first experiment showed in one place. The time fell as Theory D expected, the waits did not: after the first 31 us TensorE waits 15.3 us of its span where it waited 21.0, and under 10 were expected; its busy time there fell by 6.2. So more than half of the waits do not go away with half of the others' work, and what they consist of is open. The kernel before with halved work was not run, so how much the same cuts would have brought there is not shown either.

### Banks

```diff
+ ring_order.append(step + (1,))     # first_shift, shift, turn_o: a second place, waited for, not used
```

> The kernel before with the masks first (220.98 us), in which each transpose of shift and turn_o takes two places in the ring of banks and waits for both, and uses one: TensorE's work is the same, and the bank look-ahead is that of two-bank transposes. Theory F: 2 to 8 us slower than 220.98, so 223 to 229, with more waits of TensorE ahead of masks for the maxima's and exponentials' release. If banks don't matter: within 1 us of 220.98.

The same work in the same order, and each transpose takes two places in the ring: 225.0 us, 1.8% (4 us) above b1. So a place in the ring is dear in the old order. The stretch that had 2.0 us of waits has 3.9:

```profile
64.00:200.00 136.00, 132.12 (x1566) 86.24 (x1562) 107.46 (x163) 94.05 (x183) 53.80 (x39) 1.00 0.22 73
```

```diff
- join pairs of banks that are listed          + join every two neighbours of one batch
```

> The kernel before with the masks first, and every two neighbouring pairs of banks of one batch joined (masks, masks, products, products) instead of 38 listed ones. It saves an entry to the masks of 0.02 to 0.1 us for each further join, some 30 of them, 1 to 2 us, but needs four free banks at a time. If TensorE's entries are time: 219 to 220 us. If bank look-ahead is (Theory F): 222 us or more.

223.4 us, 1.2% above b1, as expected if four free banks at once cost more than the entries save.

## Why the prediction was wrong, point by point

- **TensorE's own work: right in sum, by luck in its terms.** -10.8 + 1.3 - 1.5 = -11.0 us; measured -11.2, which also holds the start, where the shorter warm-up alone was to shed 1.5. The pairs are as forecast: most turns take 1.37 to 1.51 us, the maxima's transposes 0.19 to 0.23 in eight of nine places (before 0.35 to 0.61), and the partners of a pair start at most 57 ns apart, most of them 1 to 7. The visits are not: a projection's return to 128 rows put back about 0.24 us each (e4), not 0.41, and eight visits fewer saved no busy time (b6), while masks first, which I had as a cost, are a saving (below). One reading was wrong from the start: the 0.44 and the 0.53 us of four transposes are the same four, once in the chain (85.53, to the end) and once start to start (85.37 to 85.90), so the 0.09 for the end of a visit has no row behind it. The rival "a matmul costs its own start" fell: 412 more matmuls, and 11.2 us less work. By the Trainium skill (TensorEngine Tiling (Array Packing), Performance Considerations), with its 60 cycles for each matmul, the estimate was 10 us more; for pairs that run at the same time on different rows the trace does not agree.
- **Waits: the step that failed.** "Buffers" was +2 us, with bounds of 0 and 6. TensorE's waits grew by 12.7 us, 8.2 of them from 64 to 200 us, where I had called TensorE the leader with 2.2 us to lose; of the signs of being wrong this one came, growth past 6 us between 64 and 200. The rival "banks" had put its deciding point at 0.07 us for each of the 160 attention pairs; from 31 to 200 us the growth is 2.5 + 8.2 = 10.7 us, 0.067 for each pair, and its 226 us are close to the 225.5 measured. I gave it 0.09, on the ground that TensorE waited no more than 1.1 us of 36 before. That was the mistake in reading: small waits before do not bound the waits after. As I read it now, a slower TensorE covers releases of the others that a faster one meets. The trace had the numbers for it: VectorE 86% and ScalarE 75% busy where TensorE leads [rows 2], all fed through eight banks. How far it is the number of banks, as the rival has it, and how far the order of steps and the others' work is settled only in part: two places for a transpose cost 4 us in the old order (b7), giving one back in the new order took 1.1 us off the waits (e12), and halving the others' work 5.7 (e9).
- **VectorE -12.4: wrong term, small effect.** It saved 2.0 us. `by_cos` was priced by L712, the same shape, at a moment (20.95) when GpSimd only issued transfers; in its place GpSimd reads the same operand in the same moment, the mean is 1943 ns instead of 1191, and 7 x 0.75 = 5.3 us are lost; the other 5 lie among operations of the start (below), `bias_o`, and normalised outputs in two operations instead of one, not sized one by one. Repairing the 5.3 (e1) did not bring time. Batch 0's maxima, where I had VectorE leading, ended at 63.1, near the 62 of the forecast (65.9 before), but batch 1 did not follow.
- **The start: wrong.** I put the factors ahead of `turn_x` at 12.8 (13.3 measured), and missed two things that the diff shows: the fills stand ahead of `rstd`, and the first load of factors, a megabyte, now stands ahead of the weights in SyncE's queue. First product 33.85 against 31.9. Undone (e5), it is worth 1.3 us at batch 1 and nothing at the end.
- **Rotary chain late: mis-sized, and hidden where I looked.** The transfers of batch 1 landed about 4 us later than the 62.2 of the rival, but TensorE came 5.4 us later than its 62.3. The chain showed up elsewhere: GpSimd's 2.4 us hold ScalarE in `high` (e1, b2), with exponentials behind it.
- **Masks first: wrong sign.** Passages from masks to products were priced at 0.06 us and counted 139 times instead of 61, 4.6 us more. Alone (b1) masks first take 3.6 us off TensorE's busy time and 2.2 us off the kernel; undone in the changed kernel (e3), they add 1.2 us of busy time.
- **The clock** was in no term. The nine timed runs of the changed kernel have mean granted clocks of 0.980 to 0.998, and spans of 226.1 to 222.8; at 0.997 and 0.998 they are 222.8 and 223.0, at 0.980 they are 226.1. None of the 85 runs of the kernel before in the five later sessions is below 0.994. The median run of the changed kernel, at 0.990, has a span of 223.7, 0.8 above those at 0.997 and 0.998: of the 2.4 us between the medians about that much goes with the clock.

## What to carry to other kernels

When an engine is 95% busy and feeds the others through a few buffers, do not take the time saved on it at its own size: here 11 us of work became 13 us of waits, and of the busy time that two undone parts put back, at most half became time. Price the slack of those that release the buffers (work of each engine in the leading stretch, queue by queue) before the saving. An order of steps and the placement of work on engines belong together: the rotary part in the old order and the old rotary part in the new order each cost 5 to 6%. Try each part alone in the old order first, as the masks, which gained 1.0%.

## What the runs showed of the hardware

- **VectorE and GpSimd hold each other up.** In the changed kernel VectorE's product of two SBUF operands takes 1.22 us alone (63.03) and 3.19 and 3.05 us when GpSimd's product of two SBUF operands began just before (87.83, 138.83); once VectorE's, begun 0.22 us later (47.30), went first: it took 1.20, and GpSimd's 3.66 instead of 2.38 (47.08). Even a VectorE operation with one input waited for GpSimd's fill: 1.89 us instead of 0.41 (the first of the two in the row at 9.81). An operation with one input in PSUM and one in SBUF kept its time (L923: 680 to 692 ns in all twelve, also at 66.29, where GpSimd's addition ran beside it). The Trainium skill (SBUF — State Buffer, Who interferes with whom) says that one engine blocks the other for the whole instruction, for two inputs in SBUF against a GpSimd instruction that reads SBUF; the rows at 87.83 and 138.83 agree, and so does the one at 47.08 with the roles changed.
- **TensorE's clock falls after waits.** In the profiled executions of e2, e3 and e5 the granted clock was 0.73 to 0.84 from 124 to 132 us, part of that stretch at its lower level; from 120 to 128 TensorE had been busy 6.7, 6.8 and 5.4 us of 8. In e7 it was 0.58 from 36 to 40, after 2.1 us of 4 (from 32 to 36). The changed kernel's own profile, busy 6.6 of 8 from 120 to 128, kept the full clock. So the same waits do not always bring it; where they do, they are paid twice.
